# Row moments of the last batch on VectorE, x1 copied out of its banks first, and all programs in another order

## The chip, the cores and the metric

The kernel runs on 8 cores of one Trainium2 chip. Each core has its own engines: TensorE (matmul, PE), VectorE (DVE), ScalarE (ACT), GpSimd (POOL) and SyncE (SP, which issues DMAs here). The time is that of the slowest core, in microseconds. The cores don't exchange data: every core computes the first two layers for all four batches, since the last layer's routing needs sums over all tokens, and writes 256 of the 2048 rows of the output.

## The reference

Input x is (4, 512, 256): 4 batches of 512 tokens with 256 channels. Three layers, each followed by a layer norm over the channels:

```
xk, xv, xr = x * mix + shifted(x) * (1 - mix)          # three mixes
k, v, r = xk @ Wk.T, xv @ Wv.T, xr @ Wr.T
a, b = a * ew + exp(k) * v, b * ew + exp(k)            # over tokens
wkv = (a + exp(u + k) * v) / (b + exp(u + k))
x1 = layernorm(x + (sigmoid(r) * wkv) @ Wo.T)
# layer 2, over tokens, with keys x1 and values ctx
out = A + exp(u + k) * (v * Bm + max(t - 1, 0))
A = ed * A + exp(k) * v ;  Bm = eg * Bm + exp(-k)
x2 = layernorm(x1 + out)
# layer 3: 8 experts of which 2 are chosen per token, and a shared one
weight of expert e = mean over all tokens that chose e
out = layernorm(x2 + experts(x2) + shared(x2))
```

The layer norm in the middle of this text is the first: mean and variance of each token's 256 channels of x + attention.

## The kernel before

Work goes in pairs (b, j): batch b of 4, and j one of two tiles of 128 channels, with the 512 tokens along the free axis. Each recurrence over tokens is one scan instruction of VectorE over 128x512. Each engine runs a program written out as a list of calls (`mix(2, 0)`, `weight_scan(1, 0)`, ...), and semaphores tie the engines. An engine takes its list strictly in order, so an instruction that waits holds all that stand behind it.

For a pair of layer 1, TensorE projects k, r and v (`project(b, m, j)`, m = 0, 2, 1) in one of three banks; ScalarE takes `exp_k` and `exp_r`; VectorE does `weight_scan`, `denominator`, `quotient`, `weighted` (ek times v), `value_scan`, `numerator` and `gate_value`, which share one scan bank, bank5; ScalarE and GpSimd compute the inverse (`log`, `inverse`, `check`, `miss`, `refine`), which `gate_value` multiplies. The mixes ahead of the projections are made on VectorE for batches 0 to 2 (`mix`, L1020) from differences by GpSimd (`x_apart`, L294), and by ScalarE and GpSimd for batch 3.

The first layer norm of batch b: `residual` (L769) transposes x into banks 3 and 4 (`wo_banks`), `out_project` (L787) adds the attention output. ScalarE reads the banks in `mean` (L506: four activations of 128x256 with a row sum) and `variance` (L520: four more), GpSimd takes rstd and shift in `scale_and_shift` (L314), ScalarE normalises to SBUF (`normalise`, L531), and TensorE transposes back to the same banks (`turn`, L798). From them ScalarE takes exp(x1), exp(-x1) and a copy (`exp_x1`, `exp_minus_x1`, `copy_x1`); `x1_used` (L764) makes the next user of a bank wait for all three. exp(-x1) goes to VectorE's `growing_scan`, exp(x1) to `cross_in` and `decaying_scan`; GpSimd (j = 0, and j = 1 of batch 0) or VectorE (j = 1 of batches 1 to 3) do `cross_value`, `cross_timed` and `cross_boost` between; `cross_sum` closes the pair. `own_norm` (L1142) is the layer norm of the core's own rows of layer 2, already by bn_stats and bn_aggr on VectorE. The experts' units (`unit`, `tanh`, `copy_gate`, `copy_up`, `gate_up_product`, `hide`, `unit_down`, `keep_y`) are strewn among batches 1 to 3. The end (`rank`, `keep_best`, `choose`, `combine`, `final_norm`) is mostly VectorE's.

Of the kernel before, what the change touches and what calls it, by code (L numbers as in the profile page):

```python
# [47 lines left out]
def build(nc, x_turned, ctx_turned, w_kvr, w_o, constants, gate_up, down, out):  # L48
    with ExitStack() as stack:
# [3 lines left out]
        def sem(name):  # L53
# [42 lines left out]
            "row_sum", "row_squares", "neg_mean", "veps", "rstd", "shift")]  # L96
        o_stats, o_mv = sb("o_stats", [P, OT, 6]), sb("o_mv", [P, OT, 2])
# [178 lines left out]
        def _(pool):  # L276
# [116 lines left out]
            cross_timed(0, 1)
            cross_residual(0, 0)
            cross_in(0, 1)
            cross_boost(0, 1)
            scale_and_shift(1)
            cross_residual(0, 1)
            check(2, 0)
            mix(3, 1)  # L400
            refine(2, 0)
            check(2, 1)
            own_scale_and_shift()
            refine(2, 1)
            cross_value(1, 0)
            check(3, 0)
            cross_timed(1, 0)
            check(3, 1)
            cross_in(1, 0)
            cross_boost(1, 0)  # L410
            cross_residual(1, 0)
            scale_and_shift(2)
            refine(3, 0)
            refine(3, 1)
            gate_up_product(0)
            gate_up_product(1)
            cross_residual(1, 1)
            cross_value(2, 0)
            cross_timed(2, 0)
            cross_in(2, 0)  # L420
            cross_boost(2, 0)
            gate_up_product(2)
            gate_up_product(3)
            cross_residual(2, 0)
            scale_and_shift(3)
            cross_residual(2, 1)
            gate_up_product(4)
            gate_up_product(5)
            cross_in(3, 0)
            cross_value(3, 0)  # L430
            cross_timed(3, 0)
            cross_boost(3, 0)
# [9 lines left out]
        def _(act):  # L442
# [63 lines left out]
            def mean(b):  # L506
# [10 lines left out]
                act.wait_ge(row_sums_done, (b + 1) * NT)  # L517
                A.activation(neg_mean[:, p, :], row_sum[:, p, :], ACT.Copy, scale=-1.0 / C).then_inc(mean_done, 1)

            def variance(b):  # L520

                p = b % PARITY
                act.wait_ge(mean_done, b + 1)
# [3 lines left out]
                act.wait_ge(row_squares_done, (b + 1) * NT)  # L527
# [3 lines left out]
            def normalise(b):  # L531
                p = b % PARITY
                act.wait_ge(shift_done, b + 1)
                for n in range(NT):
                    A.activation(x1[:, p, n, :], norm_tile(wo_banks[n // 2], n), ACT.Identity,  # L535
                                 bias=shift[:, p, n:n + 1], scale=rstd[:, p, n:n + 1]).then_inc(x1_done, 1)

            def exp_x1(b, j):

                act.wait_ge(turned, at(b, j))  # L540
# [4 lines left out]
                A.activation(xek[:, b % PARITY, j, :], wo_banks[j][:, :], ACT.Exp, bias=vec[:, 3, j:j + 1])\  # L545
# [1003 lines left out]
```

## Time and profile before

| | |
|---|---|
| Median of 3 runs (130.73 to 140.49) | 140.47 us |
| The profiled execution | 130.86 us |
| Its span on the slowest core, first to last instruction | 129.0 us |
| Spans of the 8 cores | 127.7 to 129.0 us |
| Busy: TensorE, VectorE, ScalarE, GpSimd | 113.9, 111.4, 85.8, 80.2 us |
| DMA | 10.36 MB, most of it before 32 us |

One of the three runs and the profiled execution took about 131 us and the other two 140 us; rows and times of the trace below are those of the 131 us kind, and sums are made against it.

Times in rows are microseconds from the span's start unless marked ns. A row of the timeline has its start, its length, the engine, the line in the kernel, the operation and its tiles (out<-in, without buffer numbers), and in brackets how long the engine stood idle before it and for whom. Neighbours of one kind are merged into one row with xcount, and then the length covers all of them with what lies between.

### The profile page before, as it was taken

How to read it: one execution, taken by the hardware profiler on the slowest of the kernel's cores; microseconds unless marked ns; L12 is line 12 of the kernel's file. 1: busy time of each engine (PE TensorE's matmuls, PEld its weight loads, DVE VectorE, ACT ScalarE, POOL GpSimd, SP SyncE). 2: the span in 40 equal slices, each digit the busy share in tenths (PEclk: the TensorE clock that was granted, in tenths of full speed). 3: DMA queues.
4: the chain of work that ended last, by engine and by line, in shares of the span. 5: the costliest groups of instructions: out<-in, count | busy, mean ns of one | idle time of the engine just before them, and what ended most of it. 6: DMA issues, size and time to landing. Idle time of an engine off the chain costs nothing.

```text
span 129.0 us, 1945 instructions; the slowest of 8 cores (127.7 to 129.0 us)
## 1 busy us (share of the span) xinstructions
PE 113.9 (88%) x572; PEld 76.7 (59%) x572; DVE 111.4 (86%) x240; ACT 85.8 (66%) x222; POOL 80.2 (62%) x80
## 2 busy tenths in 40 slices
PE   6989999689989899969998699799978897989950
PEld 6944443464444664428456488688747685768830
DVE  0638989995899996999999999999998999999891
ACT  3103075649999569399899879986689993543800
POOL 7303338701998999997489959679984967030021
PEclk9999999999999999999999999999999999999999
DMA  4799999995000000500000031000000000000002
GB/s 97 140 318 315 348 302 361 340 336 213 10 0 0 0 0 0 163 0 0 0 3 5 0 110 52 0 0 8 0 3 0 0 0 5 0 0 0 3 0 81
DMA packets 3306, 10.36 MB, mean 80 GB/s; under 512 B 480, under 2 KB 992, under 8 KB 2912
## 3 DMA queue, kind: packets, MB, share of 16 engines
q1 hardware_dynamic: 2864, 9.96, 24.2%
q10 hardware_dynamic: 432, 0.28, 0.8%
q8 instruction: 4, 0.07, 0.2%
q14 instruction: 6, 0.05, 0.1%
HBM read 9.98 MB, written 0.26 MB: 79 GB/s over the span
## 4 chain that ended last, share of the span: by engine, by line
DVE 53%; issue 14%; POOL 9%; ACT 8%; PE 8%; DMA 5%; POOLq 1%; DVEq 0%; ACTq 0%
DVE bank L1032 16%; DMA wk<-w_kvr 5%; DVE bank L1067 3%; DVE ekv L1084 3%; DVE xek L1132 3%; DVE er L1075 3%; DVE bank L1061 2%; DVE xsb L1032 2%; POOL xenk L340 2%; PE bank L761 2%; DVE mixed L1020 2%; DVE ekv L1050 2%; DVE hidden L1172 2%; POOL xek L347 2%; DVE xekv L1107 2%
## 5 line engine op out<-in xcount | busy, mean ns | idle before, releaser
L761 PE MATMUL bank<-mixed,wk 128*128 128x512 f32 x48 | 24.7, 596 | 0.4 <-DVE mixed L1020 0.2
L759 PE MATMUL bank<-x,wk 128*128 128x512 f32 x48 | 24.6, 595 | 0.4 <-DMA wk<-w_kvr 0.4
L875 PE MATMUL bank<-x_turned,gu 128*128 128x256 f32 x80 | 18.9, 383 | 1.1 <-DVE ekv L1050 1.1
L793 PE MATMUL bank<-wo,ekv 128*128 128x256 f32 x64 | 15.3, 385 | 2.4 <-DVE ekv L1084 2.4
L875 PEld LDWEIGHTS bank<-x_turned,gu 128*128 128x128 f32 x80 | 14.6, 190 | 3.8 <-issue 1.9
L761 PEld LDWEIGHTS bank<-mixed,wk 128*128 128x128 f32 x48 | 9.0, 190 | 12.6 <-issue 10.3
L793 PEld LDWEIGHTS bank<-wo,ekv 128*128 128x128 f32 x64 | 11.6, 190 | 5.7 <-issue 2.7
L1032 DVE TENSOR_TENSOR_SCAN bank<-bank,ek 128x512 f32<-128x512 f32 x8 | 9.8, 1231 | 4.8 <-ACT ek L471 4.4
L759 PEld LDWEIGHTS bank<-x,wk 128*128 128x128 f32 x48 | 8.6, 190 | 8.4 <-issue 7.4
L890 PE MATMUL bank<-dn,hidden 128*128 128x256 f32 x40 | 10.8, 396 | 1.5 <-ACT inv L605 0.7
L306 POOL TENSOR_TENSOR er<-er,inv 128x512 f32<-128x512 f32 x8 | 10.2, 1271 | 2.8 <-ACT inv L498 2.8
L471 ACT ACTIVATE ek<-bank 128x512 f32<-128x512 f32 x8 | 4.8, 594 | 9.2 <-PE bank L761 9.1
L312 POOL TENSOR_TENSOR inv<-inv,er 128x512 f32<-128x512 f32 x8 | 10.2, 1275 | 0.7 <-ACT er L504 0.7
L1032 DVE TENSOR_TENSOR_SCAN bank<-bank,ekv 128x512 f32<-128x512 f32 x8 | 9.8, 1230 | 0.7
L1032 DVE TENSOR_TENSOR_SCAN bank<-bank,xekv 128x510 f32<-128x510 f32 x8 | 9.8, 1227 | 0.7
L515 ACT ACTIVATE x<-bank 128x256 f32<-128x256 f32 x16 | 6.0, 380 | 5.6 <-PE bank L793 5.5
L294 POOL TENSOR_TENSOR apart<-x 128x512 f32<-128x512 f32 x3 | 3.8, 1265 | 9.1 <-DMA x<-x_turned 9.1
L890 PEld LDWEIGHTS bank<-dn,hidden 128*128 128x128 f32 x40 | 7.0, 189 | 3.9 <-ACT inv L605 1.6
L318 POOL TENSOR_TENSOR rstd<-veps,halves 128x4 f32<-128x4 f32 x4 | 4.1, 1026 | 8.3 <-ACT veps L528 8.3
L535 ACT ACTIVATE x<-bank,shift,rstd 128x256 f32<-128x256 f32 x16 | 7.8, 578 | 2.0 <-POOL shift L320 2.0
L1020 DVE SCALAR_TENSOR_TENSOR mixed<-apart,rest,x 128x512 f32<-128x512 f32 x9 | 7.9, 908 | 0.1
L334 POOL TENSOR_TENSOR xenk<-xsb,ctx 128x512 f32<-128x512 f32 x5 | 6.3, 1268 | 2.6 <-DVE xsb L1032 2.6
(152 smaller groups left out, 272.0 us busy)
## 6 DMA issues: line engine op xcount, KB each, us to landing
gu<-gate_up SPq DMA_DIRECT2D x1, 2560.0 KB, 20.4
ctx<-ctx_turned SPq DMA_DIRECT2D x4, 512.0 KB, 7.1
x<-x_turned SPq DMA_DIRECT2D x3, 512.0 KB, 10.4
x<-x_turned SPq DMA_DIRECT2D x5, 256.0 KB, 8.8
dn<-down SPq DMA_DIRECT2D x1, 1280.0 KB, 22.8
wk<-w_kvr SPq DMA_DIRECT2D x2, 256.0 KB, 7.3
wk<-w_kvr ACTq DMA_DIRECT2D x2, 128.0 KB, 6.8
wo<-w_o SPq DMA_DIRECT2D x1, 256.0 KB, 9.3
```

The lines of the kernel that those rows point to most:

```text
L306: pool.tensor_tensor(er[:, p, j, :], er[:, p, j, :], inv[:, p, j, :], ALU.mult).then_inc(check_done, 1)
L312: pool.tensor_tensor(inv[:, p, j, :], inv[:, p, j, :], er[:, p, j, :], ALU.mult).then_inc(refined, 1)
L334: pool.tensor_tensor(xenk[:, p, j, :], xsb[:, p, j, :], ctx[:, p, j, :], ALU.mult).then_inc(pool_vb, 1)
L515: A.activation(x1[:, p, n, :], norm_tile(wo_banks[n // 2], n), ACT.Identity, accum_out=row_sum[:, p, n:n + 1]).then_inc(row_sums_done, 1)
L535: A.activation(x1[:, p, n, :], norm_tile(wo_banks[n // 2], n), ACT.Identity, bias=shift[:, p, n:n + 1], scale=rstd[:, p, n:n + 1]).then_in ...
L759: pe.matmul(bank[:, :], wk[:, m, j, 1, :], x_in(b, 2), start=True, stop=False)
L761: pe.matmul(bank[:, :], wk[:, m, j, 0, :], mixed[:, b % PARITY, m, :], start=False, stop=True)\
L793: last = pe.matmul(norm_tile(wo_banks[n // 2], n), ekv[:, b % PARITY, k, n * P:(n + 1) * P], wo[:, k, :], start=False, stop=k == JT - 1, s ...
L875: last = pe.matmul(kvr_banks[u % 2][:, g * OWN:(g + 1) * OWN], gu[:, k, u, g, :], x2_turned[:, k, :], start=g == 0 and k == 0, stop=k == J ...
L890: last = pe.matmul(kvr_banks[2][:, t * C:(t + 1) * C], hidden[:, u % 2, t * P:(t + 1) * P], dn[:, u, :], start=t == 0 and u != 1, stop=u ! ...
L1020: V.scalar_tensor_tensor(mixed[:, p, m, :], apart[:, p, :], rest[:, m:m + 1], x_in(b, 0), ALU.mult, ALU.add).then_inc(mixed_done, 1)
L1032: return V.tensor_tensor_scan(dst, decay[:, j:j + 1].broadcast_to([P, dst.shape[-1]]), src, 0.0, ALU.mult, ALU.add)
```

## The change

Three edits:

1. Batch 3's row moments are taken on VectorE: `row_moments(3)` reads banks 3 and 4 with four bn_stats and four bn_aggr and writes `neg_mean` and `veps`, in place of ScalarE's `mean(3)` and `variance(3)`. GpSimd waits for it through `moments_at`, and `normalise(3)` gains a wait on `turned` that `mean(3)` had.
2. `copy_x1` is the only reader of the transposed banks. `exp_x1` and `exp_minus_x1` read its copy in SBUF, and `x1_used` waits for the copies alone. `copy_x1` gains a wait, since the exponentials of two batches before must have read its buffer.
3. The lists of calls of all four compute engines stand in another order. In it TensorE's `residual(0)` stands ahead of its first projection, and `out_project(0, ...)` behind the projections (1, 1, 0), (1, 0, 1) and (1, 2, 1); on ScalarE `exp_k(1, 1)`, `exp_r(1, 1)` and two `scale_apart(3, ...)` stand ahead of `mean(0)`, and `exp_k(2, 0)` behind `variance(0)`; on GpSimd `refine(1, 0)`, `mix(3, 0)` and `mix(3, 2)` stand ahead of `scale_and_shift(0)`.

The core of the diff, without the lists:

```diff
+        DVE_MOMENTS = (3,)
+        def moments_at(b):
+            if b in DVE_MOMENTS:
+                return row_moments_done, DVE_MOMENTS.index(b) + 1
+            return moments_done, b + 1 - sum(m < b for m in DVE_MOMENTS)
...
-                pool.wait_ge(moments_done, b + 1)
+                pool.wait_ge(*moments_at(b))
...
             def normalise(b):
                 p = b % PARITY
                 act.wait_ge(shift_done, b + 1)
+                if b in DVE_MOMENTS and b >= PARITY:
+                    act.wait_ge(turned, at(b - PARITY, JT - 1))
...
             def exp_x1(b, j):
-                act.wait_ge(turned, at(b, j))
+                act.wait_ge(x1_copied, at(b, j))
...
-                A.activation(xek[:, b % PARITY, j, :], wo_banks[j][:, :], ACT.Exp, bias=vec[:, 3, j:j + 1])
+                A.activation(xek[:, b % PARITY, j, :], x1_turned[:, b % PARITY, j, :], ACT.Exp, bias=vec[:, 3, j:j + 1])
...
-                A.activation(xenk[:, b % PARITY, j, :], wo_banks[j][:, :], ACT.Exp, scale=-1.0).then_inc(xenk_done, 1)
+                A.activation(xenk[:, b % PARITY, j, :], x1_turned[:, b % PARITY, j, :], ACT.Exp, scale=-1.0)
...
             def copy_x1(b, j):
                 if b >= PARITY:
+                    act.wait_ge(xenk_done, at(b - PARITY, j))
                     act.wait_ge(*sum_at(b - PARITY, j))
...
             def x1_used(b, j):
-                for done in (xek_done, xenk_done, x1_copied):
-                    pe.wait_ge(done, at(b, j))
+                pe.wait_ge(x1_copied, at(b, j))
...
+            def row_moments(b):
+                p, done = b % PARITY, DVE_MOMENTS.index(b) + 1
+                for n in range(NT):
+                    if n % 2 == 0:
+                        dve.wait_ge(wo_done, b * NT + n + 2)
+                    last = V.bn_stats(x1_stats[:, n, :], norm_tile(wo_banks[n // 2], n))
+                last.then_inc(row_stats_done, 1)
+                dve.wait_ge(row_stats_done, done)
+                for n in range(NT):
+                    last = V.bn_aggr(x1_mv[:, n, :], x1_stats[:, n, :])
+                last.then_inc(row_aggr_done, 1)
+                dve.wait_ge(row_aggr_done, done)
+                V.tensor_scalar(neg_mean[:, p, :], x1_mv[:, :, 0], -1.0, None, ALU.mult)
+                V.tensor_scalar(veps[:, p, :], x1_mv[:, :, 1], EPS, None, ALU.add).then_inc(row_moments_done, 1)
```

Three places of the new order follow. Names in the rows are tiles; `bank5` is the scan bank, `bank3` and `bank4` hold x1.

The first is VectorE's start, from the first mixes of batch 0 (`mixed<-apart,rest,x`) to the second `weight_scan`'s denominator. Before:

```order
L1020 SCALAR_TENSOR_TENSOR mixed<-apart,rest,x 128x512 x2
L1032 SCALAR_TENSOR_TENSOR bank5<-bank6,ek 128x512
L1020 SCALAR_TENSOR_TENSOR mixed<-apart,rest,x 128x512 x3
L1061 SCALAR_TENSOR_TENSOR bank5<-ek,eu,bank5 128x512
L1050 TENSOR_TENSOR ekv<-bank2,ek 128x512
L1075 SCALAR_TENSOR_TENSOR er<-er,bank5 128x512
L1032 SCALAR_TENSOR_TENSOR bank5<-bank6,ek 128x512
L1061 SCALAR_TENSOR_TENSOR bank5<-ek,eu,bank5 128x512
```

Now:

```order
L1033 SCALAR_TENSOR_TENSOR mixed<-apart,rest,x 128x512 x3
L1045 SCALAR_TENSOR_TENSOR bank5<-bank6,ek 128x512
L1074 SCALAR_TENSOR_TENSOR bank5<-ek,eu,bank5 128x512
L1088 SCALAR_TENSOR_TENSOR er<-er,bank5 128x512
L1063 TENSOR_TENSOR ekv<-bank2,ek 128x512
L1033 SCALAR_TENSOR_TENSOR mixed<-apart,rest,x 128x512 x3
L1045 SCALAR_TENSOR_TENSOR bank5<-bank6,ek 128x512
L1074 SCALAR_TENSOR_TENSOR bank5<-ek,eu,bank5 128x512
```

The third mix of batch 0 moved ahead of the first scan, all three of batch 1 moved together behind `weighted(0, 0)`.

The second is ScalarE from the normalisation of batch 0 to `growing_scan`'s input `xenk`. Before:

```order
L535 ACTIVATE x1<-bank3,shift,rstd 128x256 x2
L535 ACTIVATE x1<-bank4,shift,rstd 128x256 x2
L492 ACTIVATE inv<-er 128x512
L498 ACTIVATE inv<-inv 128x512
L552 ACTIVATE xenk<-bank3 128x512
L552 ACTIVATE xenk<-bank4 128x512
L545 ACTIVATE xek<-bank3,consts 128x512
L504 ACTIVATE er<-er 128x512
L559 ACTIVATE x1_turned<-bank3 128x512
```

Now:

```order
L549 ACTIVATE x1<-bank3,shift,rstd 128x256 x2
L549 ACTIVATE x1<-bank4,shift,rstd 128x256 x2
L516 ACTIVATE er<-er 128x512
L498 ACTIVATE mixed<-apart,rest 128x512
L575 ACTIVATE x1_turned<-bank3 128x512
L575 ACTIVATE x1_turned<-bank4 128x512
L559 ACTIVATE xek<-x1_turned,consts 128x512
L566 ACTIVATE xenk<-x1_turned 128x512
L559 ACTIVATE xek<-x1_turned,consts 128x512
L474 ACTIVATE pick<-ident,consts 128x128 x2
L490 ACTIVATE er<-bank1 128x512
L566 ACTIVATE xenk<-x1_turned 128x512
```

The two copies come first, the first `xenk` is sixth instead of third behind the normalisation, and the second one stands behind `pick` and `er` of `exp_r(2, 1)`.

The third is VectorE's new instructions. They stand behind `cross_sum(1, 1)` (`xek<-bank5,xeu_inv,xek`) and ahead of `hide(1)`, where before `growing_scan(2, 1)` followed. Now:

```order
L1045 SCALAR_TENSOR_TENSOR bank5<-bank6,xekv 128x510
L1120 TENSOR_TENSOR xekv<-xek,ctx 128x512
L1145 SCALAR_TENSOR_TENSOR xek<-bank5,xeu_inv,xek 128x510
L1161 BN_STATS x1_stats<-bank3 128x6 x2
L1161 BN_STATS x1_stats<-bank4 128x6 x2
L1165 BN_AGGR x1_mv<-x1_stats 128x2 x4
L1168 TENSOR_SCALAR neg_mean<-x1_mv 128x4
L1169 TENSOR_SCALAR veps<-x1_mv 128x4
L1201 SCALAR_TENSOR_TENSOR hidden<-gated,pair 128x256
L1045 SCALAR_TENSOR_TENSOR xsb<-bank6,xenk 128x510
```

Before, the stretch around that `cross_sum` read:

```order
L1172 SCALAR_TENSOR_TENSOR hidden<-gated,pair 128x256 x2
L1032 SCALAR_TENSOR_TENSOR xsb<-bank6,xenk 128x510
L1067 SCALAR_TENSOR_TENSOR bank5<-ekv,eu,bank5 128x512
L1084 TENSOR_TENSOR ekv<-bank5,inv 128x512
L1032 SCALAR_TENSOR_TENSOR bank5<-bank6,xekv 128x510
L1132 SCALAR_TENSOR_TENSOR xek<-bank5,xeu_inv,xek 128x510
L1032 SCALAR_TENSOR_TENSOR bank5<-bank6,xenk 128x510
L1113 TENSOR_TENSOR bank5<-bank5,ctx 128x510
```

`growing_scan(2, 0)` (`xsb<-bank6,xenk`) moved behind the row moments and `cross_in(2, 1)` (`xekv<-xek,ctx`) ahead of them.

## Rows read from the trace of the kernel before

**Rows 1.** Cores: span and mean granted TensorE clock, the slowest core.
```profile
core 1: 129.0 us, clock 1.000
```

**Rows 2.** The page, parts 1 and 4: busy time, and the chain by engine.
```profile
PE 113.9 (88%) x572; PEld 76.7 (59%) x572; DVE 111.4 (86%) x240; ACT 85.8 (66%) x222; POOL 80.2 (62%) x80
...
DVE 53%; issue 14%; POOL 9%; ACT 8%; PE 8%; DMA 5%; POOLq 1%; DVEq 0%; ACTq 0%
```

**Rows 3.** Waits of VectorE: for whom, us in total, times, longest us.
```profile
DVE bank L1032 <- ACT ek L471: 4.4, 3, 2.8
...
DVE xek L1132 <- POOL xek L354: 1.0, 1, 1.0
...
DVE ekv L1050 <- PE bank L761: 0.7, 1, 0.7
DVE xsb L1032 <- ACT xenk L552: 0.4, 1, 0.4
```

**Rows 4.** Timeline, VectorE, start: start us, us, instruction, idle before it.
```profile
6.01 1.41 DVE L1020 SCALAR_TENSOR_TENSOR mixed<-apart,rest,x 128x512 f32<-128x512 f32 x2
10.20 1.23 DVE L1032 TENSOR_TENSOR_SCAN bank<-bank,ek 128x512 f32<-128x512 f32 x1 [2.77 <-ACT ek L471]
11.34 3.04 DVE L1020 SCALAR_TENSOR_TENSOR mixed<-apart,rest,x 128x512 f32<-128x512 f32 x3
...
16.62 1.23 DVE L1032 TENSOR_TENSOR_SCAN bank<-bank,ek 128x512 f32<-128x512 f32 x1 [0.39 <-ACT ek L471]
```

**Rows 5.** Timeline, the same stretch, TensorE and GpSimd.
```profile
0.98 6.05 PE L905 MATMUL bank<-ones 128*128 128x128 f32 x28 [0.98 <-POOL ones L278]
7.47 1.13 PE L759 MATMUL bank<-x,wk 128*128 128x512 f32 x2 [0.45 <-DMA wk<-w_kvr]
...
11.01 1.04 PE L784 MATMUL bank<-ident,x 128*128 128x128 f32 x8
11.89 1.02 PE L759 MATMUL bank<-x,wk 128*128 128x512 f32 x2
...
11.24 1.27 POOL L294 TENSOR_TENSOR apart<-x 128x512 f32<-128x512 f32 x1 [6.93 <-DMA x<-x_turned]
14.66 1.27 POOL L294 TENSOR_TENSOR apart<-x 128x512 f32<-128x512 f32 x1 [2.15 <-DMA x<-x_turned]
```

**Rows 6.** Timeline, VectorE, `own_norm` and the instruction after it.
```profile
61.70 0.73 DVE L1145 BATCH_NORM_STATS2 o_stats<-bank 128x6 f32<-128x256 f32 x2
62.47 0.25 DVE L1149 BATCH_NORM_AGGREGATE o_mv<-o_stats 128x2 f32<-128x6 f32 x2
62.76 0.17 DVE L1152 TENSOR_SCALAR o_neg<-o_mv 128x2 f32<-128x2 f32 x1
...
62.90 0.69 DVE L1050 TENSOR_TENSOR ekv<-bank,ek 128x512 f32<-128x512 f32 x1
```

**Rows 7.** Timeline, ScalarE, batch 0: mean, variance, exponentials and copies of x1.
```profile
27.42 0.38 ACT L515 ACTIVATE x<-bank 128x256 f32<-128x256 f32 x1 [2.82 <-PE bank L793]
...
31.36 0.20 ACT L528 ACTIVATE veps<-row_squares 128x4 f32<-128x4 f32 x1
...
38.22 1.07 ACT L552 ACTIVATE xenk<-bank 128x512 f32<-128x512 f32 x2
...
40.39 1.07 ACT L559 ACTIVATE x_turned<-bank 128x512 f32<-128x512 f32 x2
```

**Rows 8.** Timeline, 33 to 41 us: GpSimd and VectorE.
```profile
33.17 1.28 POOL L306 TENSOR_TENSOR er<-er,inv 128x512 f32<-128x512 f32 x1 [0.20 <-ACT inv L498]
...
33.74 1.25 DVE L1020 SCALAR_TENSOR_TENSOR mixed<-apart,rest,x 128x512 f32<-128x512 f32 x1
...
39.01 2.32 DVE L1032 TENSOR_TENSOR_SCAN xsb<-bank,xenk 128x510 f32<-128x510 f32 x2
```

**Rows 9.** Timeline, 73 us: GpSimd and VectorE.
```profile
73.32 1.27 POOL L354 TENSOR_TENSOR xek<-xek,x_turned 128x512 f32<-128x512 f32 x1
...
73.51 1.62 DVE L1107 TENSOR_TENSOR xekv<-xek,ctx 128x512 f32<-128x512 f32 x1
```

More of the change, by code:

```diff
@@ L609, in _ @@
             exp_r(0, 0)
-            exp_k(0, 1)
             log(0, 0)
             inverse(0, 0)
+            exp_k(0, 1)
             exp_r(0, 1)
-            miss(0, 0)
             log(0, 1)
             inverse(0, 1)
+            miss(0, 0)
+            exp_k(1, 0)
             miss(0, 1)
-            pick_half()
-            exp_k(1, 0)
             exp_r(1, 0)
+            log(1, 0)
+            inverse(1, 0)
+            exp_k(1, 1)
+            scale_apart(3, 0)
+            miss(1, 0)
@@ L621, in _ @@
+            exp_r(1, 1)
+            scale_apart(3, 2)
             mean(0)
             variance(0)
-            log(1, 0)
-            exp_k(1, 1)
-            inverse(1, 0)
-            scale_apart(3, 0)
-            scale_apart(3, 2)
-            exp_r(1, 1)
-            miss(1, 0)
-            normalise(0)
-            log(1, 1)
-            inverse(1, 1)
-            exp_minus_x1(0, 0)
-            exp_minus_x1(0, 1)
-            exp_x1(0, 0)
+            exp_k(2, 0)
+            log(1, 1)
@@ L636, in _ @@
+            exp_r(2, 0)
+            inverse(1, 1)
+            normalise(0)
             miss(1, 1)
+            scale_apart(3, 1)
             copy_x1(0, 0)
             copy_x1(0, 1)
+            exp_x1(0, 0)
+            exp_minus_x1(0, 0)
             exp_x1(0, 1)
-            exp_r(2, 0)
-            exp_k(2, 0)
-            scale_apart(3, 1)
-            mean(1)
+            pick_half()
+            exp_r(2, 1)
+            exp_minus_x1(0, 1)
             log(2, 0)
             exp_k(2, 1)
+            mean(1)
@@ L659, in _ @@
             square(0, 0)
-            exp_x1(1, 1)
-            copy_x1(1, 1)
+            square(0, 1)
+            exp_k(3, 1)
             miss(2, 1)
-            exp_k(3, 1)
             own_normalise()
             exp_r(3, 1)
-            log(3, 0)
             inverse(3, 0)
             own_copy()
-            square(0, 1)
+            exp_minus_x1(1, 1)
+            exp_x1(1, 1)
             log(3, 1)
+            miss(3, 0)
             inverse(3, 1)
             A.preload_act_table_set(EXP_TANH)
-            miss(3, 0)
@@ L1345, in _ @@
             mix(0, 2)
+            mix(0, 1)
             weight_scan(0, 0)
-            mix(0, 1)
+            denominator(0, 0)
+            quotient(0, 0)
+            weighted(0, 0)
             mix(1, 0)
             mix(1, 2)
-            denominator(0, 0)
-            weighted(0, 0)
-            quotient(0, 0)
+            mix(1, 1)
             weight_scan(0, 1)
@@ L1396, in _ @@
             numerator(2, 0)
-            growing_scan(1, 0)
+            own_norm()
             gate_value(2, 0)
-            weight_scan(3, 0)
-            own_norm()
-            weighted(3, 0)
-            denominator(3, 0)
-            quotient(3, 0)
             weight_scan(3, 1)
@@ L1408, in _ @@
             numerator(2, 1)
+            cross_in(1, 1)
             gate_value(2, 1)
-            center_gate()
+            growing_scan(1, 0)
+            value_scan(3, 0)
+            weighted(3, 1)
+            numerator(3, 0)
+            gate_value(3, 0)
             growing_scan(1, 1)
             cross_value(1, 1)
-            weighted(3, 1)
-            cross_in(1, 1)
             cross_timed(1, 1)
```

261 lines of the change are left out of this document (133 added, 128 removed).

## The prediction

> **What bounds the kernel now.** I read the clock and the spans first: the slowest core takes 129.0 us with TensorE at full clock [rows 1], so no change of clock is in what follows, and its trace stands for the time. The profiled execution took 130.86 us, so 1.86 us lie around the span. The median of the three runs shown, 140.47 us, lies 7% above it; the lowest, 130.73 us, agrees with the profile. My sum is made against 130.86 us, an execution whose clock was whole, and 2% of that is 2.6 us, about what a measurement of this kernel can tell from no change.
>
> Busy time and the chain of waits come next. TensorE and VectorE are both near 87% busy, but the chain that ended last is VectorE for 53% of the span, TensorE for 8% [rows 2]. VectorE's own waits are few: three for an `ek` of ScalarE, 4.4 us in all (2.77 ahead of the first scan, then 0.39 and 1.25), 1.0 us for GpSimd, 0.7 for TensorE, 0.4 for an `xenk` [rows 3]. So this is a VectorE program with 3.8 us of holes after its first scan, and none over 0.5 us after 51 us. The first scan cannot start before the weights land at 7.47 us [rows 4, 5]. A change gains here only by fewer microseconds of VectorE work, or by filling these holes; work taken from ScalarE is worth nothing in itself.
>
> **Row moments of batch 3.** VectorE gains 4 bn_stats, 4 bn_aggr and 2 tensor_scalar. The same kinds run in `own_norm`: two stats take 0.77 us from 61.70 to 62.47 and each further one starts 0.33 later (0.73 us cover both, 0.41 each with their overlap); two aggregates take 0.29 us, each further one 0.08; the two small ones 0.14 [rows 6]. That is 0.77 + 0.66 + 0.29 + 0.16 + 0.14 = **+2.0 us**. They stand on VectorE's path with no hole near them, so all of it counts. Bounds: 1.8 (no gaps) to 3.0, if the second bank's wait on `wo_done` holds VectorE; `out_project(3, 1)` needs the `z_done` of a gate_value that stands three VectorE instructions, about 2.7 us, ahead, time enough for TensorE to fill the first bank, and the second follows while the first is read. I take no wait.
>
> ScalarE loses 8 activations with accumulators and 2 small ones: for batch 0 they take from 27.42 to 31.56, 4.1 us [rows 7]. Price on the path: nothing, since VectorE covers it. If that cover went, it would be a gain.
>
> The Trainium skill (Perfetto Trace Analysis, Optimizing Scalar/DVE Operations) advises the other direction: with VectorE saturated, offload to ScalarE. By that rule alone the sum would be 130.86 + 2.0 = 132.9 us; it lies in my second rival.
>
> **The copy first.** `x1_used` now waits for the copies alone, and both exponentials read the copy in SBUF. The next batch's transposes can start two exponentials earlier, but TensorE's waits are not on the path. The cost is that `exp_minus_x1(0, 0)`, for which VectorE's growing scan waits, now has two copies (1.07 us [rows 7]) and `exp_x1(0, 0)` ahead of it. This is priced below with the order.
>
> **The new order, hole by hole.**
> *Start.* Before, `mix(0, 1)` stood behind the first scan and met GpSimd's `x_apart(1)` (11.24 to 12.51): three mixes took 3.04 us, where two take 1.41 [rows 4, 5]. Three without contention would be about 2.0. Now `mix(0, 1)` is in the 2.77 us hole, which removes 0.7 of work from behind the scan and the 1.0 of contention: **-1.7**. Its lower end is -0.7, if another mix takes over the contention. The candidates are the mixes of batch 1: they would stand at 13.9 to 16 us and `x_apart(2)` begins when its data land at 14.66, for 1.27 [rows 5]. One may wait: I take **+0.6** of 0 to 1.27. `residual(0)` moves ahead of the first projection: its 8 transposes take 1.04 us, some 0.9 to the start of the next matmul, of which 0.45 fits between the end of the warm-up (7.03) and the weights (7.47) [rows 5]: **+0.4**, up to 0.9 if x lands with the weights.
>
> *The waits of 0.39, 0.69 and 1.25.* The third is for the `ek` of (1, 1), because `exp_k(1, 1)` stood behind `mean(0)` and `variance(0)` on ScalarE; it now stands ahead of them. The 0.69 was a projection behind `out_project(0)`; three projections now stand ahead of that. The 0.39 goes since three mixes and a `weighted` precede the second scan and its `ek`, due at about 15.5 (four projections of 1.75 us from 7.9, and the exponential). **-2.3** [rows 3]. The `mix(2, 1)` at 33.74 took 1.25 instead of 0.74 beside a GpSimd instruction begun at 33.17 [rows 8]; it now meets GpSimd's small instructions of `scale_and_shift(0)`: **-0.5**.
>
> *The first growing scan: a new wait.* `out_project(0, 1)` stands behind three projections and its `z_done` comes about 3 us later, since `weight_scan(1, 0)`, its denominator and quotient are ahead: `mean(0)` starts near 30.6 instead of 27.42. From there to the first `exp_minus_x1` took 10.8 us (to 38.22) [rows 7]. Fewer instructions ahead of `normalise(0)` save 0.6, copies and `exp_x1` add 1.6: it starts at 42.4, ends at 43.0. VectorE: the scan began at 39.01; seven instructions more are now ahead (two scans of 1.25, five of about 0.68, 5.9 us) [rows 4, 6, 8], less the 3.05 us saved up to there (1.3 at the start and at the 0.69 hole, 1.25, 0.5): 41.9. So it waits about 1.0, and the second growing scan, whose exponential is behind `exp_x1(0, 1)`, `pick_half` and `exp_r(2, 1)`, another 0.5: **+1.5**, bounds 0 and 5. While it waits, `gate_value(1, 1)`, `weight_scan(2, 1)` and all VectorE work stand behind it, and `out_project(1, 1)`, `mean(1)` and the second x1 chain wait for that `gate_value`.
>
> *The 1.0 for GpSimd.* `cross_sum(0, 0)` now has `weight_scan(2, 1)`, denominator and quotient ahead of the scan it needs; GpSimd's chain of seven instructions of 1.27 from 41.5 ends at 50.3, VectorE arrives at 50.5. **-1.0** [rows 3], thin.
>
> *Middle.* `cross_in(1, 1)` took 1.62 instead of 0.69 because GpSimd's residual began 0.19 earlier [rows 9]. It now stands at about 66, where GpSimd waits for `miss(3, 0)`: -0.9. `cross_in(3, 1)` and two `hide` now stand beside GpSimd chains: +0.6. Together **-0.3**, bounds -0.9 and +1.5.
>
> Both rows, and that at 33.74, show a VectorE instruction with two SBUF inputs ending one length after GpSimd's ends [rows 8, 9]. The Trainium skill (SBUF — State Buffer, Who interferes with whom) states it as an exclusive lock held for the whole instruction: by it the mix among `x_apart(2)` would cost up to the whole 1.27 or nothing, depending on who issues first, instead of my 0.6.
>
> *Tail.* The 0.4 for `xenk` at 98.49 goes [rows 3]; `keep_sums(3)` may wait 0.3 for `route(3)`, which is behind `unit(9)` and `unit_down(6)`: **-0.1**. The combining and the last normalisation are unchanged.
>
> Sum: 0.4 - 1.7 + 0.6 - 2.3 - 0.5 + 1.5 - 1.0 - 0.3 + 2.0 - 0.1 = -1.4. Predicted: 130.86 - 1.4 = **129.4 us**.
>
> **Rivals.**
> *The holes close and none opens.* The growing scans' wait (1.5) and the contention (0.6 + 0.6) do not come: 129.4 - 2.7 = 126.7, and anything down to there from 128.2. For it: my times for both chains at 42 us are a microsecond apart, less than their error. Against it: ScalarE has eleven instructions there between `normalise(0)` and the second exponential, each with a wait of its own.
> *The first half gives back what it gains.* `refined` or `projected` late by half a microsecond at some of the sixteen scans, `cross_sum(0, 0)` waiting again: +1.5 to +4, 131 to 133.4; where every hole stays as it was, only the row moments count, 132.9. For it: `gate_value(0, 0)` meets its `refined` within 0.1 us in my working and `own_norm` its `own_turn`.
> *Slower: the x1 chain of batch 0 is late.* Place: the growing scan at 42 us, behind `out_project(0, 1)`, `mean(0)`, three GpSimd instructions and the two copies. Each microsecond later than 43 is one on the end. At 1.4 us later the gain is gone; from 4.1 us later, a wait of over 5 us in all, the kernel is over 133.5, more than 2% slower. GpSimd's `mix(3, 0)` and `mix(3, 2)` (1.27 each) stand ahead of `scale_and_shift(0)`, and a late `scale_apart(3, 2)` would do that. Then the row moments are unpaid: 134.
>
> **How the numbers follow.** Forecast (128.2 to 131) 0.48; holes close 0.25; given back 0.16; late chain 0.11. The forecast's low edge lies at the 2% bound, so faster by over 2% is the first rival and 0.02 of the forecast: 0.27. Slower is the last: 0.11. Within 2%: 0.62. The range goes from 126.9, which leaves 0.05 of the first rival out, to 132.8, which leaves out 0.03 of the second and all of the last, 0.19 together.
>
> **What would show it right or wrong.** Right: first scan near 10.6, the second by 16.6; no wait for `ek` behind `mean`; growing scans with 0.5 to 2 us of wait at 42 to 45; row moments 2.0 us with no wait ahead; VectorE still over 86% busy and the chain's largest part. Wrong: a new VectorE wait over 2 us anywhere, or two SBUF-input instructions on VectorE of 1.2 us and more at over four places.

## The result, and the profile after

| | Before | After |
|---|---|---|
| Median of all runs of the comparison | 131.19 us (21 runs) | 132.49 us (21 runs) |
| Ratio after to before, 95% interval | | 1.0081 [1.0054, 1.0109] |
| The profiled execution, its span | 130.86, 129.0 us | 130.72, 128.9 us |
| Busy: TensorE, VectorE, ScalarE, GpSimd | 113.9, 111.4, 85.8, 80.2 us | 112.9, 113.5, 83.0, 80.6 us |

The change makes the kernel 0.8% slower: within 2%, but outside the uncertainty, and in the other direction than my 129.4 us. The ratio leaves out executions in which one half of the chip ran at a lower clock than the other; medians do not.

The two profiled executions are alike in time, and that hides what happened. The spans of the cores after, against 127.7 to 129.0 before:

```profile
core 0: 128.9 us, clock 0.997
core 1: 126.8 us, clock 1.000
core 2: 128.4 us, clock 0.987
core 3: 126.5 us, clock 0.997
core 4: 126.6 us, clock 0.996
core 5: 126.5 us, clock 0.997
core 6: 128.9 us, clock 0.994
core 7: 126.9 us, clock 0.987
```

Five cores are faster than any core before. Three take over 128 us, for two different reasons, and the slowest core is the time. The page, parts 1 and 4, beside [rows 2]:

```profile
PE 112.9 (88%) x572; PEld 76.9 (60%) x572; DVE 113.5 (88%) x250; ACT 83.0 (64%) x204; POOL 80.6 (62%) x80
...
DVE 34%; POOL 22%; issue 16%; PE 11%; DMA 8%; ACT 3%; SPq 3%; POOLq 1%; DVEq 0%
```

VectorE is fuller by 2.1 us. It is still the chain's largest part, and GpSimd is now the second. VectorE's waits on core 0, beside [rows 3]:

```profile
DVE bank L1045 <- ACT ek L483: 2.0, 1, 2.0
DVE xsb L1045 <- ACT xenk L566: 1.3, 2, 0.9
...
DVE r_sums L1212 <- PE bank L839: 0.4, 1, 0.4
DVE xek L1145 <- POOL xek L366: 0.3, 1, 0.3
```

The `ek` waits behind the first scan and the one for TensorE are gone, as forecast. The growing scans' new wait is there at 1.3 us, and the row moments are below.

**Two stretches tell the cores apart.** I split each core's time at its second weight scan. Before, it starts at 15.2 to 16.6 us and VectorE's last instruction ends 110.3 us later, on all eight cores. After, it starts at 15.1 to 18.1 us, and the end follows 108.7 us later on six cores and 109.65 later on cores 2 and 7. So behind the second scan the change saves 1.57 us on six cores, and every loss is in the two places where cores differ.

*Start.* VectorE's and GpSimd's timeline of core 0, then of core 3:

```profile
14.06 4.11 DVE L1033 SCALAR_TENSOR_TENSOR mixed<-apart,rest,x 128x512 f32<-128x512 f32 x3
18.09 1.22 DVE L1045 TENSOR_TENSOR_SCAN bank<-bank,ek 128x512 f32<-128x512 f32 x1
...
14.68 1.27 POOL L306 TENSOR_TENSOR apart<-x 128x512 f32<-128x512 f32 x1 [2.15 <-DMA x<-x_turned]
15.90 1.72 POOL L318 TENSOR_TENSOR er<-er,inv 128x512 f32<-128x512 f32 x1
```

```profile
13.67 2.07 DVE L1033 SCALAR_TENSOR_TENSOR mixed<-apart,rest,x 128x512 f32<-128x512 f32 x3
15.66 1.23 DVE L1045 TENSOR_TENSOR_SCAN bank<-bank,ek 128x512 f32<-128x512 f32 x1
...
15.35 1.52 POOL L306 TENSOR_TENSOR apart<-x 128x512 f32<-128x512 f32 x1 [2.58 <-DMA x<-x_turned]
```

The same three mixes take 4.11 us on core 0 and 2.07 on core 3. On core 0 `x_apart(2)` (L306) gets in while they run and `check(0, 0)` (L318) is ready behind it. The second mix pays for the one and the third for the other: one by one they take 0.74, 1.76 and 1.77 us. On core 3 the data land 0.7 us later and it is GpSimd that waits, 1.52 us in place of 1.27. Cores 3, 4, 5 and 7 pay nothing, cores 1 and 2 one turn (3.1 us), cores 0 and 6 two (4.1).

*TensorE, 100 to 110 us.* The timeline of core 2, and its granted clock (the eighth column, in stretches of 2 us):

```profile
99.96 1.89 PE L888 MATMUL bank<-x_turned,gu 128*128 128x256 f32 x8
103.83 1.19 PE L903 MATMUL bank<-dn,hidden 128*128 128x256 f32 x4 [1.97 <-DVE hidden L1201]
...
105.67 4.83 PE L888 MATMUL bank<-x_turned,gu 128*128 128x256 f32 x16
```

```profile
102.00:104.00 2.00, 0.17 (x1) 0.20 (x2) 1.90 (x4) 0.23 (x1) 2.00 (x3) 1.00 0.00 0
104.00:106.00 2.00, 2.00 (x7) 1.66 (x7) 1.97 (x6) 1.97 (x3) 1.47 (x2) 0.68 0.03 8
106.00:108.00 2.00, 2.00 (x6) 1.53 (x5) 2.00 (x5) 0.07 (x1) 1.21 (x1) 0.50 0.00 0
108.00:110.00 2.00, 2.00 (x11) 1.75 (x10) 1.96 (x16) 1.60 (x4) 0.00 (x0) 0.97 0.00 0
```

On every core TensorE now waits 1.97 us for `hide(5)`. Before, its longest wait from 92 us to the last batch's sums was 0.90 (core 1):

```profile
97.17 1.09 PE L803 MATMUL bank<-ident,x 128*128 128x128 f32 x8 [0.90 <-ACT x L535]
```

Behind the wait of 1.97 cores 2 and 7 are granted 0.50, the 1.2 GHz level. There units 8 and 9 are 4.83 us of matmuls without a pause, where on core 0, at full clock, they take 1.89 and 1.99 us with a wait of 0.47 between them. `route(3)` is late, and VectorE waits for the last batch's sums:

```profile
113.14 0.20 DVE L1212 COPY r_sums<-bank 128x40 f32<-128x40 f32 x1 [1.36 <-PE bank L839]
```

That is 1.36 against 0.4 us elsewhere, and the 0.95 that these two cores lose. The row moments on core 0, beside [rows 6]:

```profile
84.96 1.41 DVE L1161 BATCH_NORM_STATS2 x_stats<-bank 128x6 f32<-128x256 f32 x4
86.41 0.38 DVE L1165 BATCH_NORM_AGGREGATE x_mv<-x_stats 128x2 f32<-128x6 f32 x4
86.82 0.17 DVE L1168 TENSOR_SCALAR neg_mean<-x_mv 128x4 f32<-128x4 f32 x1
...
86.97 0.42 DVE L1201 SCALAR_TENSOR_TENSOR hidden<-gated,pair 128x256 f32<-128x256 f32 x1
```

From 84.96 to 86.97 are 2.01 us, with no wait ahead.

### The profile page after: what moved, and what is told of

It is laid out like the page before. It is cut to its first block, busy times and chain, and to the rows that moved or that the text cites. A ratio compares the mean times of both kernels' runs of the same rounds, so it can differ in the third digit from the quotient of the medians.

```text
span 128.9 us, 1927 instructions; the slowest of 8 cores (126.5 to 128.9 us)
## 1 busy us (share of the span) xinstructions
PE 112.9 (88%) x572; PEld 76.9 (60%) x572; DVE 113.5 (88%) x250; ACT 83.0 (64%) x204; POOL 80.6 (62%) x80
## 4 chain that ended last, share of the span: by engine, by line
DVE 34%; POOL 22%; issue 16%; PE 11%; DMA 8%; ACT 3%; SPq 3%; POOLq 1%; DVEq 0%
DVE bank L1045 10%; DMA x<-x_turned 8%; POOL xek L366 3%; DVE ekv L1097 3%; POOL xek L359 3%; POOL xenk L352 3%; POOL xenk L346 3%; DVE xek L1145 3%; PE bank L775 2%; PE bank L773 2%; POOL inv L324 2%; POOL rstd L330 2%; PE bank L857 2%; PE bank L903 2%; PE bank L888 2%
## 5 line engine op out<-in xcount | busy, mean ns | idle before, releaser
L318 POOL TENSOR_TENSOR er<-er,inv 128x512 f32<-128x512 f32 x8 | 10.6, 1327 | 2.5 <-ACT inv L510 2.5
L306 POOL TENSOR_TENSOR apart<-x 128x512 f32<-128x512 f32 x3 | 3.8, 1266 | 9.1 <-DMA x<-x_turned 9.1
L504 ACT ACTIVATE inv<-er 128x512 f32<-128x512 f32 x8 | 5.1, 633 | 6.4 <-DVE er L1088 6.4
L1033 DVE SCALAR_TENSOR_TENSOR mixed<-apart,rest,x 128x512 f32<-128x512 f32 x9 | 8.4, 969 | 0.1
L366 POOL TENSOR_TENSOR xek<-xek,x_turned 128x512 f32<-128x512 f32 x6 | 7.7, 1282 | 0.2
```

What stands on the lines that cost most here:

```text
L318: pool.tensor_tensor(er[:, p, j, :], er[:, p, j, :], inv[:, p, j, :], ALU.mult).then_inc(check_done, 1)
L366: pool.tensor_tensor(xek[:, p, j, :], xek[:, p, j, :], x1_turned[:, p, j, :], ALU.add).then_inc(pool_s, 1)
L1033: V.scalar_tensor_tensor(mixed[:, p, m, :], apart[:, p, :], rest[:, m:m + 1], x_in(b, 0), ALU.mult, ALU.add).then_inc(mixed_done, 1)
```

## The experiments

In the texts below "the changed kernel" is the kernel after.

**The changed kernel again,** in a second comparison.

> The changed kernel as it is, on the same chip as the three that follow. Theory: it pays twice at random, at the start (a core whose mixes lose their turn twice starts its second scan 2 us later than the others) and after the hole (a core whose clock falls ends 1.0 us later), and the slowest of eight cores sets the time; ratio 1.003 to 1.011 to the kernel before, and in the profile the cores differ in their second scan by 2 to 3 us while every core with a full clock needs 108.7 us from there to its end, where the kernel before needs 110.3. Rival: the first comparison was chance, and it is 0.998 to 1.003.

Measured: 1.0043 [1.0018, 1.0068]. From first to second scan the cores take 5.4 us (two), 6.4 to 6.5 (four) and 7.4 to 7.5 (two). Four of eight fall to half clock behind the hole and need 109.65 to 109.8 us from their second scan, the others 108.7. Both losses are there, in other cores: they are drawn anew each time. The two ratios of the changed kernel, 1.008 and 1.004, are the spread to keep in mind below: each experiment has its own comparison with the kernel before, and they were not all made on one chip.

**Taking the mixes' rival away.**

```diff
             def x_apart(b):
                 pool.wait_ge(in_x[b][0], 16)
                 if b >= PARITY:
                     pool.wait_ge(*mixed_at(b - PARITY, MIXES[-1]))
+                if b == 2:
+                    pool.wait_ge(*mixed_at(1, MIXES[-1]))
```

> The changed kernel with one wait more: GpSimd's x_apart(2) starts only when VectorE has done its three mixes of batch 1. Theory A (the port at 14 to 18 us): in the changed kernel these three mixes take 2.07 us on cores 3, 4, 5 and 7, but 3.1 us on cores 1 and 2 and 4.1 us on cores 0 and 6, where each loses its turn to a GpSimd instruction, and the slowest core sets the time. Then here they take about 2.07 us on all eight cores, the second weight scan starts by 16 us on all of them (15.1 to 18.1 before), and the time falls by 0.8 to 2 us against the changed kernel, to a ratio of 0.993 to 1.002 to the kernel before (the changed kernel has 1.008). Rival: which core is last is set by the granted clock and not by the start; then the spans of cores 0 and 6 fall in the profile and the median stays within 0.4 us of the changed kernel's.

Measured: ratio 1.000 [0.996, 1.004]. The mixes on core 0:

```profile
14.22 2.07 DVE L1035 SCALAR_TENSOR_TENSOR mixed<-apart,rest,x 128x512 f32<-128x512 f32 x3
16.20 1.22 DVE L1047 TENSOR_TENSOR_SCAN bank<-bank,ek 128x512 f32<-128x512 f32 x1
```

First to second scan is 5.40 us on all eight cores, and the full-clock cores still need 108.7 us from there: GpSimd's later `x_apart(2)` and `check(0, 0)` cost nothing. Theory A stands, core by core. The ratio is 0.4 to 0.8% under those of the changed kernel, but in 11 of the 12 executions a pair of cores (0 and 1, 2 and 3, 4 and 5, or 6 and 7) fell in clock together (see the end), and then those cores are often the slowest; the twelfth took 129.82 us.

The second scan starts at 15.1 to 16.3 us on seven cores, but at 18.95 on core 5, which the expectation did not have. There TensorE stood 2.00 us for x behind its warm-up, its granted clock was 0.64 from 8 to 10 us and 0.50 from 10 to 12, and the first scan came at 13.56 us, against 9.7 to 10.9 elsewhere.

**Filling TensorE's hole.**

```diff
             unit(7)
+            fill_hole()      # 7 products of ones, 128x128, into r_bank[:, 0:P]
             unit_down(5)
```

> The changed kernel with seven 128x128 products of ones on TensorE, into a corner of a bank that is free then, between unit(7) and unit_down(5): the place where TensorE waits 1.97 us for hide(5) at 101 us on every core. They leave the results alone. Theory B (a hole, then the clock): after that hole cores 2 and 7 were granted half the clock for 2 to 3 us, units 8 and 9 took 4.8 us there in place of 3.9, and VectorE waited 1.4 us for the last batch's sums where the others waited 0.4. Then with the hole filled no core shows a granted clock under 0.9 between 102 and 110 us, VectorE waits 0.4 us ahead of keep_sums(3) on all cores, and cores that would have dipped end 1.0 us sooner: the median falls by 0.2 to 1 us against the changed kernel (ratio 1.000 to 1.006 to the kernel before). Rival: the clock falls whatever TensorE does in that hole; then dips of the same size stand there still and the ratio stays 1.006 to 1.010.

Measured: 0.9992 [0.9968, 1.0016]. Core 3's TensorE:

```profile
103.18 1.72 PE L932 MATMUL bank<-ones 128*128 128x128 f32 x14
105.32 1.10 PE L904 MATMUL bank<-dn,hidden 128*128 128x256 f32 x4 [0.41 <-DVE hidden L1210]
```

`unit_down(5)` starts no sooner, since it still waits for the same `hide(5)`; only what TensorE did meanwhile is different. All eight cores need 108.7 us from the second scan, and no stretch between 102 and 112 us is under full clock. Over executions in which no pair of cores fell (see the end), a core with a mean clock of 0.96 to 0.988, the mark of this dip, is 50 of 96 after, 2 of 288 before and 0 of 32 here. Theory B stands: useless work saves time by keeping the clock. In 9 of the 13 executions here a pair fell. The start's spread is still there (5.4 to 7.4 us).

**Both edits.**

> The changed kernel with both edits: x_apart(2) waits for VectorE's mixes of batch 1, and the seven products of ones stand in TensorE's hole ahead of unit_down(5). Theory (start and hole are two separate losses): no core's mixes lose their turn (first scan to second scan 5.40 us on all cores, as with the wait alone), no core's clock falls between 102 and 110 us (as with the fill alone), so every core needs 108.7 us from its second scan to its end; where no other fall of the clock comes in, the slowest core ends at about 127.5 us and the run takes 129.3 to 130.0 us: ratio 0.988 to 0.996 to the kernel before. Rival: the granted clock of whole pairs of cores, which fell to 0.81 at 83 to 84 us on cores 2 and 3 of the profiled run with the wait alone, takes over as what sets the time: then the ratio is 0.997 to 1.003, no better than either edit alone.

Measured: all cores 5.4 us from first to second scan but core 0 (6.1), and the six full-clock cores of the profile 108.7 from there. The one execution with no core at a lower clock took 129.84 us, against 130.69 for the best of 17 of the kernel before. In the other seven a pair of cores fell, so there is no ratio: what the theory says of each core holds, and the rival sets the time.

**Closing the hole by order.** GpSimd's `gate_up_product(5)` goes ahead of `cross_value(3, 0)`, VectorE's `hide(5)` behind `growing_scan(3, 1)`, TensorE's `unit_down(6)` ahead of `unit(9)`; `x_apart(2)` waits.

> The changed kernel with the wait of x_apart(2), and the hole of TensorE closed by order in place of filled: GpSimd makes the product of unit 5 ahead of cross_value(3, 0), where it stands idle for 2.2 us, VectorE does hide(5) right behind growing_scan(3, 1), some 3.4 us sooner, and TensorE takes unit_down(6) ahead of unit(9). Theory: unit_down(5) needs no wait at 101 us; TensorE has the same work and then waits for hide(6) and gate_hidden(7) instead, in two holes of 0.7 to 1.3 us rather than one of 1.97; if the clock falls after a long hole alone, it stays over 0.9 on every core, and the time is as with the fill (ratio 0.988 to 0.998). Rival: the sum of idle time counts, or the holes come out at 2 us or more at the new place: then the clock still falls on some cores, and the ratio is 0.997 to 1.005.

Measured: **0.9948 [0.9916, 0.9979]**: 0.5% faster than the kernel before, within 2% but outside the uncertainty, and below both ratios of the changed kernel. TensorE on core 2:

```profile
100.69 1.03 PE L905 MATMUL bank<-dn,hidden 128*128 128x256 f32 x4
...
104.75 1.10 PE L905 MATMUL bank<-dn,hidden 128*128 128x256 f32 x4 [0.88 <-DVE hidden L1203]
107.09 1.99 PE L890 MATMUL bank<-x_turned,gu 128*128 128x256 f32 x8 [1.24 <-DVE hidden L1203]
```

The hole of 1.97 has become 0.88 and 1.24. Cores need 109.1 us from the second scan (0.35 more than with the fill), and one of eight, core 7, still falls to 0.50 behind the second hole. The theory had none. Over all executions, of the cores whose pair had not fallen, the mark of the dip is on 16 of 56 here, on 101 of 186 of the changed kernel, and on none of 158 in the three versions with filled holes: fewer falls, not none.

**The same, with those two holes filled** (three and four products).

> The version with the wait of x_apart(2) and with hide(5) early (ratio 0.995), and products of ones in the two holes that it leaves TensorE: three ahead of unit_down(6), where TensorE waits 0.87 us, and four ahead of unit(9), where it waits 1.24 us (one product takes 0.25 us). Theory (hole, then clock): one core in eight still fell to half its clock behind these holes and needed 110.2 us from its second scan to its end; filled, no core falls there, all need 109.1 us, and the time is 0.990 to 0.995 of the kernel before. Rival: the fall of whole pairs at 83 to 84 us sets the time now; then it stays at 0.994 to 0.998.

Measured: no core falls there, and the only undisturbed execution took 129.47 us, the lowest of any full version. In seven of eight a pair fell, so no ratio: open whether it beats the one above.

**The moments back on ScalarE,** in the changed order.

```diff
-        DVE_MOMENTS = (3,)
+        DVE_MOMENTS = ()
...
+            mean(3)
+            variance(3)
             normalise(3)
```

> The changed kernel with the moments of the last batch back on ScalarE: mean(3) and variance(3) stand ahead of normalise(3), row_moments(3) is gone, all else stays. The forecast's term: the moments cost VectorE 2.01 us at 85 us with no wait ahead of them, so without them VectorE ends 2.0 us sooner, if the later normalise (ScalarE has 4.2 us of work more there) is still in time for the exps of batch 3: then 2.0 us less than the changed kernel, a ratio of 0.991 to 0.995. Rival: the normalised rows come about 2 to 3 us later, turn(3) and growing_scan(3, 0) late with them, and VectorE stands for most of what it saved: within 0.7 us of the changed kernel, ratio 1.003 to 1.010.

Measured: 1.058 [1.051, 1.065], 6 us slower than the changed kernel. Neither half of the expectation had it. On core 0, ScalarE gets to `mean(3)` only at 88.22, behind the exps and copies of the units, and TensorE stands:

```profile
88.53 1.13 PE L905 MATMUL bank<-dn,hidden 128*128 128x256 f32 x4
95.62 1.97 PE L818 MATMUL bank<-ident,x 128*128 128x128 f32 x8 [5.97 <-ACT x L549]
...
97.86 4.03 PE L890 MATMUL bank<-x_turned,gu 128*128 128x256 f32 x16
```

```profile
88.00:92.00 4.00, 1.66 (x28) 1.00 (x16) 3.54 (x8) 3.93 (x19) 0.00 (x0) 0.98 0.00 2
92.00:96.00 4.00, 0.38 (x2) 0.38 (x3) 1.19 (x2) 2.13 (x5) 3.54 (x4) 0.50 0.01 2
```

After 6 us of waiting all eight cores are at 0.50, and VectorE waits 4.9 us for sums. This is the price of one place in ScalarE's list. TensorE's last product for the banks ends at about 85.0 us here, and ScalarE stands idle for 1.93 us up to 87.68, so moments put ahead of that pause would come sooner. What they would cost there was not measured.

**The moments alone, in the order of before:** `row_moments(3)` ahead of `cross_value(2, 1)`, `mean(3)` and `variance(3)` gone.

> The kernel before with the row moments alone: VectorE takes those of the last batch ahead of cross_value(2, 1), ScalarE's mean(3) and variance(3) are gone, no other instruction moves. The forecast's term: +2.0 us, as VectorE is busy there and these 2.01 us lie on its path, less what ScalarE's earlier normalise gives back: hide(4) and the exps of batch 3 were waited for 0.2 us at most. Then 1.4 to 2.2 us slower, ratio 1.011 to 1.017. Rival: x1's chain of the last batch bounds the stretch from 88 to 98 us and comes 2 to 3 us sooner: then within 0.7 us, ratio 0.995 to 1.005.

Measured: 1.022 [1.016, 1.029], above the 1.017 at most of the expectation. The moments take 2.06 us, as priced, but the cores need 112.4 to 114.5 us in place of 110.3. Core 5, TensorE:

```profile
92.75 1.99 PE L887 MATMUL bank<-x_turned,gu 128*128 128x256 f32 x8
96.63 1.13 PE L902 MATMUL bank<-dn,hidden 128*128 128x256 f32 x4 [1.89 <-DVE total L1205]
98.65 1.97 PE L815 MATMUL bank<-ident,x 128*128 128x128 f32 x8 [0.89 <-ACT x L549]
```

What VectorE does 2 us later, TensorE gets 2 us later. A hole of 1.89 us opens at 94.7, and all eight cores are granted 0.50 behind it, core 5 for about 6 us. The term was 2.0; the fall of the clock is a second price, and no run here takes the two apart.

**An eighth of the moments' input:** the version at 0.9948, with `[:, 0:32]` on the tile of 256 columns that bn_stats reads. The row moments leave out the rest, so the output is not the reference's.

> The version with the wait and hide(5) early, in which the four bn_stats of the last batch read 32 of their 256 columns: its row moments are those of an eighth of each row, so the output is not the reference's; all else is the same. The forecast's term: the moments lie on VectorE's path, 0.33 us start to start for each of the four. If a quarter of that is the fixed part, they take 0.4 us in place of 1.4, and each core ends 0.9 to 1.1 us sooner after its second scan (108.0 to 108.2 us in place of 109.1). Rival: VectorE has slack behind them (the exps of batch 3 or a product of GpSimd come last), and the end moves by less than 0.3 us. It also shows whether the fall of pairs of cores to 0.81 at 83 to 84 us has to do with the moments: it came in 11 of 12 runs of the same version, and if they raise it, it comes seldom here.

Measured: 0.985 [0.979, 0.991]. On core 4 the four take 0.52 us in place of 1.41:

```profile
81.89 0.52 DVE L1163 BATCH_NORM_STATS2 x_stats<-bank 128x6 f32<-128x32 f32 x4
```

Seven cores need 108.0 us from the second scan in place of 109.1. The moments lie on the path. Whether they bear on the fall of pairs stays open: a late one, as in the last section, came in 3 of 8 executions here, against 3 of 9 of the changed kernel and 6 of 8 of the version with two filled holes on the same chip, and 11 of 12 of the version at 0.9948 on another.

**The copy first alone, in the order of before:** each `copy_x1` ahead of its batch's exps.

> The kernel before with the copy ahead of the exps alone: in ScalarE's list copy_x1 stands ahead of the exps of its batch, the exps read the copy, and out_project of the next batch waits for the copy alone. The forecast: the exps come up to 1.2 us later, so the growing scans of a batch wait for them longer (forecast 1.5 us in all in the changed order), and nothing waits for the banks there: 0 to 1.5 us slower, ratio 1.000 to 1.012. Rival: residual(b) and out_project(b) stood for these banks, and TensorE's waits for them at 66 and 82 us (0 and 0.74 us) go: up to 0.7 us faster, ratio 0.994 to 1.000.

Measured: in every execution a pair of cores fell, so no ratio; the undisturbed cores need 114.2 us in place of 110.3, 3.9 us more. VectorE's waits on core 4, against 0.4 for `xenk` before:

```profile
DVE xsb L1033 <- ACT xenk L552: 4.2, 3, 2.0
```

**The exps on the banks again, in the changed order** (with the wait and the early `hide(5)`).

> The version with the wait of x_apart(2) and hide(5) early, in which the exps of x1 read its banks again: they wait for the turn alone, out_project of the next batch waits for both exps and the copy, and both exps of (1, 1) stand ahead of own_normalise, since behind own_copy they would wait in a circle with own_back. Else the order is that of the changed kernel. Theory: in this order the copy ahead of the exps is what frees the banks in time; without it residual(1) and out_project(1) wait for the last exp of batch 0, some 3 us longer, mean(1) and x1 of batch 1 come late, and a core needs 0.5 to 3 us more than 109.1 from its second scan to its end. Rival: the copy first brings nothing here either; TensorE has that much slack, and it is 109.1 within 0.4 us.

Measured: 1.074 [1.069, 1.079]. The cores need 118.1 to 120.7 us in place of 109.1. TensorE's and VectorE's waits on core 0:

```profile
PE bank L800 <- ACT xenk L568: 3.5, 2, 3.1
PE bank L860 <- ACT xek L561: 2.5, 1, 2.5
```

```profile
DVE x_stats L1164 <- PE bank L809: 5.0, 1, 5.0
...
DVE o_stats L1177 <- PE bank L860: 2.5, 1, 2.5
```

`residual` and `own_turn` wait for banks that the exps still read, and VectorE waits for their products. I had expected 0.5 to 3 us more, and it is 9 to 11.6; all eight cores are also granted 0.50 in one stretch or more, so a part of this is the clock's. Both exps of (1, 1) had to move ahead of `own_normalise` for it. With the changed lists as they are (run e4_exps_from_banks) there is no time to show, since the exps and `own_back` wait for each other in a circle. The order and the copy first belong together: as tried here, the copy first alone costs 3.9 us, and the order without it 9 or more.

**A pause for TensorE** at 82 us: `unit_down(0)` waits for `row_stats_done`.

> The version with the wait and hide(5) early, in which unit_down(0) waits for VectorE's bn_stats of the last batch, so that TensorE stands for about 1.4 us at 82.2 us, just ahead of the place where pairs of cores fell to 0.81 of the clock in 11 of 12 runs. Theory P: the fall comes of TensorE's unbroken work from 78 to 87 us; with the pause it comes in under a third of the runs, and the time falls to that of the runs without it, ratio 0.988 to 0.993, as TensorE makes the pause good in its waits at 87 us (0.75 us) and at 89 us (0.42 us). Rival: the fall doesn't hang on this place; it comes as often, here or a little later, and the time is 0.994 to 1.000.

Measured: 1.006 [1.004, 1.008]; the undisturbed cores need 110.5 us in place of 109.1. Pairs fell in 5 of 9 executions, where theory P had under a third, and in the profile at the same 83 to 84 us. That speaks for the rival, that the fall does not hang on that stretch being unbroken; 5 of 9 is too few to say that the pause changes nothing.

## Why the prediction was wrong, point by point

- **Start, first scan +0.4:** right. 10.65 us on the slowest core, against 10.20.
- **Start, `mix(0, 1)` into the hole, -1.7:** right where the next term allows it. Three mixes take 2.08 us ahead of the scan, and first to second scan is 5.40 us in place of 6.42.
- **Mixes of batch 1 beside `x_apart(2)`, +0.6 of 0 to 1.27:** **this step failed.** It costs 0, 1.0 or 2.0. The upper bound was wrong, because I counted one GpSimd instruction; `check(0, 0)` stands ready behind it and takes a second turn. And 0.6 was a mean over cores, where the kernel's time is that of the slowest of eight: with both ends likely, the slowest core pays the upper one. Against my 5.6 us from first to second scan, cores 0 and 6 took 7.43: 1.8 us. The rule that I cited from the Trainium skill (SBUF — State Buffer, Who interferes with whom), a lock held for the whole instruction, agrees with the rows: one mix pays for one GpSimd instruction, and three take 2.07, 3.1 or 4.1 us here. By it alone the dear end was 1.27 for the one instruction that I counted; with `check(0, 0)` it is the 2.0 measured. In the kernel before, where on core 6 `x_apart(1)` was 0.8 us under way when the mixes began, they paid for its rest only: 2.34 us, against 3.04 on core 1.
- **Waits of 0.39, 0.69, 1.25 and the mix at 33.74, -2.3 and -0.5:** right. None is left; the three mixes of batch 2 take 0.73 to 0.75.
- **Growing scans +1.5:** 1.3 measured (0.93 and 0.39).
- **`cross_sum(0, 0)` -1.0:** -0.7; a wait of 0.3 is left.
- **Middle -0.3:** right. `cross_in(1, 1)` went from 1.62 to 0.68 us; `cross_in(3, 1)` costs 0.42 more, and the two `hide` at 92 and 96 us 0.23 and 0.54. I had left out that two more slow places of before go, `cross_in(2, 1)` with 1.00 and a `hide` with 0.79: about -0.5 in all.
- **Row moments +2.0:** 2.01. But "price on the path: nothing" for the work taken from ScalarE was borne out only in the order of before. In the new one the same work put back, at the place tried, costs 6 us. The Trainium skill (Perfetto Trace Analysis, Optimizing Scalar/DVE Operations) says that offloading from a saturated VectorE to ScalarE may make sense; here the run that did so was the slower by 6 us.
- **Tail -0.1:** right on six cores, with 0.4 for 0.3. On cores 2 and 7 `keep_sums(3)` waits 1.36. I named the wait and took TensorE's clock for given ("no change of clock is in what follows"): **the second step that failed.** I worked out when VectorE gets to `hide(5)`, and not what TensorE does until then.

Behind the second scan I had -1.0 (0.7 for the mix moved out, and the terms from the waits of 0.69 and 1.25 on); six cores show -1.57, with each term within 0.3 us; the other 0.5 us lies in small gaps that I did not trace. The failed steps come to +1.8 on a core that loses two turns and +1.0 on one whose clock falls. With the first, 129.4 + 1.8 - 0.6 = 130.6, where the profiled execution took 130.72; with both on one core it is 131.6. Without pair falls the median was 131.7 us after (12 executions) and 131.0 before (36): the slowest of eight draws of two lotteries, on a path 1.6 us shorter. That is 0.5%. Behind the 0.8% are nine executions, and in three of them a pair of cores also fell late (last section). The cause of that is open, and the prediction, which took the clock for given, had no place for it.

Of my rivals, "the first half gives back what it gains" came nearest in size, but its place (`refined`, `projected`, `cross_sum`) is not where it happened. Of my own signs of error neither came: no new VectorE wait is over 2 us, and the contention is at one place. They looked at one core, and asked VectorE about a loss that began on TensorE. One sign of being right, VectorE as the chain's largest part, held all the same, though at 34% in place of 53, with GpSimd at 22 in place of 9.

## What to carry to other kernels

On a program of several cores, price contention at its worst core, and count every instruction that stands ready behind the one that takes the port; if the data's arrival decides who goes first, one wait that fixes the order may be worth more than the overlap. When an order moves an instruction that TensorE waits for, work out the length of TensorE's hole as well: here waits of 1.9 us and more cost some or all cores the clock, and a few products of ones in them cost nothing. Edits that go with an order (copy first, moments moved) have a price that depends on it: test the order with and without each.

## What the runs showed of the hardware that I had not expected

- A fall of the granted clock needed no long idle time: waits of 0.87 and 1.24 us with 1.1 us of work between them were followed by 0.50 on one core of eight, 1.97 by 0.50 on 2 and on 4 of eight, 1.89 (with 0.89 close behind) and 5.97 on all. With 1.72 of the 1.97 us filled, on none.
- A second kind of fall: both cores of a pair go to 0.81 at the same time and stay there to the end. In the version with both edits, cores 2 and 3 (core 2 shown, clock in the eighth column):

```profile
80.00:82.00 2.00, 2.00 (x11) 1.77 (x10) 2.00 (x3) 2.00 (x7) 0.76 (x2) 1.00 0.00 0
82.00:84.00 2.00, 2.00 (x11) 1.75 (x10) 1.97 (x8) 1.26 (x3) 1.57 (x2) 0.96 0.00 0
84.00:86.00 2.00, 2.00 (x26) 1.47 (x28) 1.97 (x8) 0.51 (x2) 1.32 (x2) 0.81 0.03 8
```

  TensorE had not been idle. Such a core needs 3.4 us more from its second scan here, 1.3 in the version at 0.9948 and 4.7 with the copy first alone. A fall as late as this (mean clock 0.87 to 0.955) came in 15 of 30 executions after and in none of 61 before, at 83 to 84 us in these orders and at 67 us with the copy first alone. The pause and the narrower moments did not end it. What sets it off is open. It came in 11 of 12 executions of the version at 0.9948, whose other one took 129.73 us against a median of 130.43.
